# Attention, router and expert block: expert bias sums, weight load order and the inverse deviation of the expert tail

### What is the reference?

```python
def _moe(x, wg, w1, b1, w2, b2):            # 2048 tokens, E = 8 experts, D = 256, FF = 1024
    gates = jax.nn.softmax(xf @ wg, axis=-1)
    idx = jnp.argmax(gates, axis=-1)
    ...                                      # place of each token in its expert, at most cap = 256
    disp = jnp.zeros((E * cap, D), x.dtype).at[slot].set(xf, mode='drop')
    h = jnp.einsum('ecd,edf->ecf', disp, w1) + b1[:, None, :]
    y = jnp.einsum('ecf,efd->ecd', h, w2) + b2[:, None, :]
    return jnp.where(keep[:, None], gate_val[:, None] * y[slot], 0.0)

x = x + cross_attention(layernorm(x), ctx)   # 77 context rows
h = layernorm(x)
y1 = _ln(h + _mha(h), ln1_g, ln1_b)
y2 = _ln(y1 + _moe(y1), ln2_g, ln2_b)        # _ln: (x - mu) * rsqrt(var + eps) * g + b
out = x + y2
```

### What was edited?

- UNITS moves folding units forward: 28 units instead of 32 are left for the last step, and expert 5 is finished in step 8 before its last gap.
- The bias sums of experts 0 to 4 follow the second gap of their step. That of expert 5 is made in step 8, that of expert 6 in the last step before its last gap (16 units), and only that of expert 7 behind the steps. The last three go through bank TB.
- b1 is loaded as 64 values for each partition (32 KB) and broadcast to 32 columns in the matmul, instead of being loaded padded to 32 columns (1 MB). All 32 rows of a group then hold the sum, b2 is loaded to 32 rows, and the matrix of ones becomes one of 1/32.
- In the tail the bias matmuls of experts 0 and 1 come first and that of e + 2 follows the matmuls of expert e; before, five came first.
- The deviation in the tail is Sqrt on ScalarE and the inverse `reciprocal` on VectorE. VectorE's order of operations for neighbouring experts changes with it. One Sqrt on a scratch value stands ahead of the tail.
- Token numbers are kept as integers in the dispatched rows, so the conversion (`toki`) goes.
- GpSimd issues the scatter of tile 6 at the end of step 8 instead of in the last step, and that of tile 7 ahead of `without_expert(6)` instead of behind it.

```diff
...
-UNITS = [(8, 8, 0), (2, 5, 2), (2, 5, 2), (2, 5, 2), (2, 3, 4), (2, 5, 2), (3, 5, 2), (2, 5, 2), (0, 12, 4), (9, 7, 16)]
...
+UNITS = [(8, 8, 0)] + [(2, 6, 2)] * 5 + [(2, 5, 2)] * 2 + [(2, 10, 4), (8, 4, 16)]
...
         x_ft = arena[:, 0:4096].rearrange("p (j c n) -> p j c n", j=NJ, c=2)
-        b1pad = arena[:, 4096:6144].rearrange("p (t e m) -> p t e m", t=FT, e=E)
         wn_sb = arena[:, 6144:7168].rearrange("p (w c d) -> p w c d", w=2, c=2)
...
         disp_f = disp[:, :, :].rearrange("p t w -> p (t w)")
+        disp_i, tok_i = disp[:, :, :].bitcast(I32), cst[:, C_TOK:C_TOK + T].bitcast(I32)
+        slots_i = arena[:, :].bitcast(I32).rearrange("p (e s w) -> p e s w", e=E, s=2)
         zero = disp[:, T - 2:T, :].rearrange("p t w -> p (t w)")
...
         b12p = sb("b12p", [P, E, D])
+        b1c = sb("b1c", [P, FT, E])
...
         placec = sb("placec", [P, 32], BF16)
-        c256, ones = sb("c256", [P, P]), sb("ones", [P, P])
+        c256, c32 = sb("c256", [P, P]), sb("c32", [P, P])
         onesb, before = sb("onesb", [P, P], BF16), sb("before", [P, P], BF16)
...
         rs = {n: sb(f"rstd_{n}", [P, 2, L]) for n in "xhyb"}
-        mvz, rsz, nmr = sb("mv_z", [P, E, 2, 2]), sb("rstd_z", [P, E, 2]), sb("nmr", [P, E, 2])
-        toki = sb("toki", [P, E, 2], I32)
+        mvz, sdz, rsz, nmr = sb("mv_z", [P, E, 2, 2]), sb("dev_z", [P, E, 2]), sb("rstd_z", [P, E, 2]), sb("nmr", [P, E, 2])
...
             sp.dma_start(rows[:, :, :].rearrange("p r d -> p (r d)"), rows_in.partition_broadcast(P)).then_inc(s_rows, 16)
-            sp.dma_start(b1pad.rearrange("p t e m -> p (t e m)"), b1p).then_inc(s_b1, 16)
+            sp.dma_start(b1c[:, :, :].rearrange("p t e -> p (t e)"), b1t).then_inc(s_b1, 16)
             sp.dma_start(ring[:, 1].rearrange("p w t d -> p (w t d)"), w12in[1]).then_inc(s_w[1], 16)
...
             sp.wait_ge(s_zb, 1)
-            sp.dma_start(b12p[0:1, :, :].rearrange("p e d -> p (e d)"), b2).then_inc(s_b2, 16)
+            sp.dma_start(b12p[0:32, :, :].rearrange("p e d -> p (e d)"), b2.partition_broadcast(32)).then_inc(s_b2, 16)
             sp.wait_ge(s_zero, 1)
...
                 pool.wait_ge(s_var[n], j + 1)
-                if n == "z":
-                    var, dst = mvz[:, j, :, 1], rsz[:, j, :]
-                else:
-                    var, dst = mv[n][:, j % 2, :, 1], rs[n][:, j % 2, :]
+                var, dst = mv[n][:, j % 2, :, 1], rs[n][:, j % 2, :]
                 if j:
...
             pool.memset(onesb[:, :], 1.0).then_inc(s_const, 1)
-            pool.memset(ones[:, :], 1.0).then_inc(s_const, 1)
+            pool.memset(c32[:, :], 1.0 / 32).then_inc(s_const, 1)
             pool.wait_ge(s_tri, 1)
...
             pool.memset(b12p[:, :, :], 0.0).then_inc(s_zb, 1)
-            pool.memset(zero, 0.0).then_inc(s_zero, 1)
+            pool.memset(zero, 0.0).then_inc(s_zz, 1)
+            pool.wait_ge(s_zz, 1)
+            pool.memset(disp_i[:, T - 2:T, TOK], NTOK).then_inc(s_zero, 1)
             for k in range(NJ + 3):
...
                     rstd("x", k + 1)
-                if 3 <= k < NJ + 2:
+                if 3 <= k < NJ + 1:
                     if k == 3:
...
                         pool.wait_ge(s_cst, 16)
-                        pool.tensor_copy(disp[:, :, TOK], tokc).then_inc(s_tok, 1)
+                        pool.tensor_copy(disp_i[:, :, TOK], tok_i).then_inc(s_tok, 1)
                         pool.wait_ge(s_tok, 1)
                     scatter(k - 3)
-                if k >= 3:
-                    if k < NJ + 2:
+                if 3 <= k < NJ + 1 or k == NJ + 2:
+                    if k < NJ + 1:
                         pool.wait_ge(s_y1, k - 1)
...
                     kept_rows(k)
+                if NJ <= k < NJ + 2:
+                    scatter(k - 2)
                 if k == NJ + 1:
-                    scatter(k - 2)
+                    without_expert(k - 3)
                 if 2 <= k < NJ + 2:
...
-            rstd("z", 0)
-            rstd("z", 1)
             for e in range(E):
-                if e + 2 < E:
-                    rstd("z", e + 2)
                 pool.wait_ge(s_zo, e + 1)
...
                     c = (e * 2 + s) * D
-                    pool.indirect_dma_start(out=out_rows, out_offset=bass.IndirectOffsetOnAxis(ap=toki[:, e, s:s + 1], axis=0),
+                    pool.indirect_dma_start(out=out_rows, out_offset=bass.IndirectOffsetOnAxis(ap=slots_i[:, e, s, TOK:TOK + 1], axis=0),
                                             in_=zo[:, c:c + D], in_offset=None,
...
-            for e in range(E + 3):
-                if e < E:
-                    act.wait_ge(s_xeTp, e + 1)
-                    copy(xeT[:, e % 4].rearrange("p c n -> p (c n)"), xeT_banks[e % 3][:, :], s_xeT)
-                if e >= 3:
-                    z_norm(e - 3)
+            def xeT_copy(e):
+                act.wait_ge(s_xeTp, e + 1)
+                copy(xeT[:, e % 4].rearrange("p c n -> p (c n)"), xeT_banks[e % 3][:, :], s_xeT)
+            def z_deviation(e):
+                act.wait_ge(s_var["z"], e + 1)
+                act.activation(sdz[:, e, :], mvz[:, e, :, 1], ACT.Sqrt, bias=epst[:, 0:1]).then_inc(s_sd, 1)
+            act.wait_ge(s_eps, 2)
+            act.activation(nmr[:, 0, :], mhalf[:, :], ACT.Sqrt, bias=epst[:, 0:1], scale=-1.0).then_inc(s_sd, 1)
+            for e in range(3):
+                xeT_copy(e)
+            for e in range(E):
+                z_deviation(e)
+                if e + 3 < E:
+                    xeT_copy(e + 3)
+                z_norm(e)
...
                 dve.wait_ge(s_bp, e + 1)
-                dve.tensor_tensor(b12p[:, e, :], PP[:, 1, 0:D], b12p[:, e, :], ALU.add).then_inc(s_b12, 1)
+                dve.tensor_tensor(b12p[:, e, :], PP[:, 1, 0:D] if e < E - 3 else TB[:, 0:D], b12p[:, e, :], ALU.add).then_inc(s_b12, 1)
...
                     route(k - 2)
-                done = (sum(sum(u) for u in UNITS[:k]) + sum(UNITS[k][:1])) // 16
-                if added < done:
+                done = (sum(sum(u) for u in UNITS[:k]) + sum(UNITS[k][:2])) // 16
+                if 1 <= k <= NJ and added < min(done, E - 3):
                     if added == 0:
...
                     setup_bo2()
+                if k == NJ:
+                    b12_add(E - 3)
                 if k >= 2:
                     stats_b(k - 2)
-            while added < E:
-                b12_add(added)
-                added += 1
+            b12_add(E - 2)
+            b12_add(E - 1)
...
                     c = (e * 2 + s) * D
-                    dve.scalar_tensor_tensor(zt[:, c:c + D], ye_banks[e % 5][:, s * D:(s + 1) * D], slots[:, e, s, GATE:GATE + 1],
+                    last = dve.scalar_tensor_tensor(zt[:, c:c + D], ye_banks[e % 5][:, s * D:(s + 1) * D], slots[:, e, s, GATE:GATE + 1],
                                              slots[:, e, s, 0:D], ALU.mult, ALU.add)
-                dve.tensor_scalar(toki[:, e, :], slots[:, e, :, TOK], float(NTOK), None, ALU.add).then_inc(s_z, 1)
+                last.then_inc(s_z, 1)
...
+            def inverse_deviation(e):
+                dve.wait_ge(s_sd, e + 2)
+                dve.reciprocal(rsz[:, e, :], sdz[:, e, :]).then_inc(s_rs["z"], 1)
...
                     expert_sum(e)
+                if 1 <= e <= E:
+                    inverse_deviation(e - 1)
+                if e < E:
+                    sum_stats(e)
+                if 1 <= e <= E:
+                    minus_mean_rstd(e - 1)
                 if e >= 2:
                     gained(e - 2)
-                if 1 <= e <= E:
-                    minus_mean_rstd(e - 1)
                 if e < E:
-                    sum_stats(e)
+                    sum_variance(e)
                 if e >= 2:
                     expert_out(e - 2)
-                if e < E:
-                    sum_variance(e)
...
                     pe.wait_ge(s_bo2, 2)
+                else:
+                    pe.wait_ge(s_b12, e)
+                b = PP[:, 1, 0:D] if e < E - 3 else TB[:, 0:D]
                 for t in range(FT):
                     g = t % 4
-                    last = pe.matmul(PP[32 * g:32 * (g + 1), 1, 0:D], b1pad[:, t, e, :], ring[:, e % 2, 1, t, :], start=(t < 4), stop=(t >= 4),
+                    last = pe.matmul(b[32 * g:32 * (g + 1), :], b1c[:, t, e:e + 1].broadcast_to([P, 32]), ring[:, e % 2, 1, t, :], start=(t < 4), stop=(t >= 4),
                                      tile_position=(0, 32 * g))
...
                     attended(k)
-                finished = gap(k, 0)
+                gap(k, 0)
                 if k >= 2:
...
                     x1_rep(k + 1)
-                if done_b < finished:
+                finished = gap(k, 1)
+                if 1 <= k <= NJ and done_b < min(finished, E - 3):
                     if k >= 2:
                         pe.wait_ge(s_r, k - 1)
-                    if done_b:
-                        pe.wait_ge(s_b12, done_b)
                     b12_sums(done_b)
```

(55 more changed lines are left out.)

### Where does the old version spend its time?

How to read it: one execution, slowest core, us unless ns; L and a number is a source line. 1 busy time by engine, 2 the same in 40 slices (tenths; PEclk the granted TensorE clock), 3 DMA queues, 4 the chain that set the end, 5 groups by cost and what they waited for, 6 DMA issues and landing times.

```text
span 250.8 us, 3341 instructions
## 1 busy us (share of the span) xinstructions
PE 202.5 (81%) x1042; PEld 157.5 (63%) x1042; DVE 154.6 (62%) x501; ACT 63.9 (25%) x169; POOL 125.2 (50%) x198
## 2 busy tenths in 40 slices
PE   2769999999998997898998995899955988995000
PEld 2548887686785776776876874768644836873000
DVE  0442032959989899799899899684740012987730
ACT  2010103133342152251332341322211002552310
POOL 1614022223387577476676665672673000388884
PEclk9968959999999999999999998999995999999555
DMA  6999999560002823003804811038186548002101
GB/s 188 373 384 416 425 413 394 185 285 0 0 1 86 292 88 126 3 0 118 341 5 128 332 43 64 0 84 352 49 286 211 175 122 340 4 23 84 58 27 57
DMA packets 11691, 41.12 MB, mean 164 GB/s; under 512 B 1726, under 2 KB 4818, under 8 KB 10265
## 3 DMA queue, kind: packets, MB, share of 16 engines
q1 hardware_dynamic: 9058, 35.45, 38.3%
q0 software_dynamic: 2096, 5.05, 5.3%
q10 hardware_dynamic: 520, 0.42, 0.6%
HBM read 29.64 MB, written 12.62 MB: 168 GB/s over the span
## 4 chain that ended last, share of the span: by engine, by line
PE 56%; DVE 16%; POOL 9%; issue 9%; DMA 6%; ACT 2%; POOLq 1%; SPq 0%; DVEq 0%
PE psW L861 16%; PE psTB L767 6%; PE psP L838 5%; POOL out_x L364 4%; PE psQ L811 4%; PE psKV L831 3%; DMA ring<-in_w12in 3%; PE psP L872 3%; PE psTA L792 3%; PE psTB L786 2%; DVE xres L516 2%; PE psTB L774 2%; DMA x_sb<-in_x_tok 2%; PE psV L819 2%; DVE disp L582 2%
## 5 line engine op out<-in xcount | busy, mean ns | idle before, releaser
L861 PE MATMUL psW<-ring 128*128 128x256 f32 x256 | 65.4, 404 | 5.4 <-DMA ring<-in_w12in 5.4
L861 PEld LDWEIGHTS psW<-ring 128*128 128x128 f32 x256 | 50.6, 203 | 15.8 <-DMA ring<-in_w12in 6.2
L767 PE MATMUL psTB<-arena,wc 128*128 128x256 f32 x64 | 15.7, 388 | 5.6 <-DVE xres L516 4.6
L300 POOL DMA_INDIRECT slot_rows<-disp,slot x16 | 16.3, 1016 | 6.5 <-issue 4.6
L364 POOL DMA_INDIRECT out_x<-disp,toki x16 | 16.5, 1032 | 4.2 <-issue 4.2
L257 POOL TENSOR_TENSOR disp<-xres,rows 128x512 f32<-128x512 f32 x8 | 10.2, 1270 | 14.7 <-DVE o_sb L555 13.4
L811 PE MATMUL psQ<-win_sb,hT 128*128 128x256 f32 x64 | 16.4, 401 | 0.7 <-ACT hT L376 0.7
L767 PEld LDWEIGHTS psTB<-arena,wc 128*128 128x128 f32 x64 | 11.6, 189 | 7.9 <-issue 5.3
L251 POOL TENSOR_TENSOR vareps_z<-mv_z,epst 128x2 f32<-128x2 f32 x8 | 3.5, 432 | 25.7 <-DVE mv_z L725 25.6
L263 POOL TENSOR_TENSOR hb<-h_sb,bo 128x512 f32<-128x512 f32 x8 | 10.1, 1266 | 12.2 <-DVE bo L657 11.6
L838 PE MATMUL psP<-wo_sb,oT 128*128 128x264 f32 x64 | 16.1, 395 | 0.0
(11 more groups left out here) (162 smaller groups left out, 434.6 us busy)
## 6 DMA issues: line engine op xcount, KB each, us to landing
ring<-in_w12in SPq DMA_DIRECT2D x8, 2048.0 KB, 8.1
slot_rows<-disp SPq DMA_DIRECT2D x8, 514.0 KB, 23.2
arena<-slot_rows SPq DMA_DIRECT2D x7, 514.0 KB, 6.1
out_x<-x_sb SPq DMA_DIRECT2D x8, 256.0 KB, 7.9
arena<-in_x_fm SPq DMA_DIRECT2D x1, 1536.0 KB, 20.6
x_sb<-in_x_tok SPq DMA_DIRECT2D x1, 1536.0 KB, 23.4
arena<-in_b1p SPq DMA_DIRECT2D x1, 1024.0 KB, 14.9
win_sb<-in_win SPq DMA_DIRECT2D x1, 768.0 KB, 11.9
```

Of the source, the lines that this page charges most:

```text
L300: pool.indirect_dma_start(out=xdisp, out_offset=bass.IndirectOffsetOnAxis(ap=slot[:, l, j:j + 1], axis=0), in_=disp[:, l * NJ + j, :], in_ ...
L767: last = pe.matmul(TB[:, h * L * P:(h + 1) * L * P], wc[:, c, h * P:(h + 1) * P], x_ft[:, j, c, :], start=(c == 0), stop=(c == 1))
L861: mm = pe.matmul(AC[:, c * D:(c + 1) * D], ring[:, e % 2, 0, t, c * P:(c + 1) * P], ring[:, e % 2, 1, t, :], start=(t == 0), stop=(t == 7))
```

### How fast was the old version?

| What | us |
|---|---|
| median of 3 runs (lowest, highest) | 254.4 (251.99, 255.1) |
| the profiled execution's own time | 252.66 |
| its span in the profile | 250.8 |
| PE busy, VectorE busy, GpSimd busy | 202.5, 154.6, 125.2 |
| PE busy in the stretch from 181 to 191 us | 4.63 |
| PE busy in the stretch from 212 to 229 us | 17.00 |

### What happened to the run time?

Change in run time: -5.9%.

The changed kernel took 238.57 us as the median of 4 runs (237.79 to 239.51), the kernel before 253.45 us (251.99 to 255.1): a ratio of 0.9413, 95% interval 0.9331 to 0.9494, or 14.9 us less. The forecast was 237.5 us, between 233 and 242.

A forecast was written before the change was run, and what follows sets the result against it. Two stretches set the end: TensorE's wait and serial work before the expert tail, and GpSimd's queue in the tail. 13 + 4 = 17 us off 254.4, start and steps net near zero: 237.5 us, between 233 and 242.

The forecast's parts named there:

- The term of the head: Before the expert tail: earlier last weight load removes a 5.4 us wait and some serial work; first expert's transposes 13 us earlier.
- then held by the slots: End of the head: first expert's transposes, near 194.5 us, would wait for its slots, issued at 191.6 us, needing 3.0 us.
- The term of the tail: Expert tail: GpSimd relieved of Sqrt and reciprocal, period 3.95 to 3.1 us, tail 43 to about 39 us: 4 us.
- net near zero in start and steps: Start and steps 1 to 8: up to 2.8 us added work, partly in idle time, against about 2 us given back.
- The 2 us from the load: Start: 1 MB less ahead of the x loads gives back about 2 us.
- The cost in the steps: Steps 1 to 8: four units and one more bias sum add up to 2.8 us, partly in TensorE's idle time.
- The rival of ScalarE: Tail: alternating Sqrt with Identity and Copy raises the period from 3.1 to 5.3 us; no gain, 254.5 us; no separate chance.

### Why the forecast held, and where one of its terms did not

**Main cause.** The kernel got 14.9 us faster (253.45 to 238.57 us, ratio 0.9413). The largest part, about half, is that TensorE no longer stands idle for the last weight load ahead of the expert tail, nor runs slowed behind that wait. Before, the load was issued at 182.36 us, TensorE waited 5.37 us for it, and the 32 matmul records behind it took 9.33 us, in a stretch whose granted clock was 0.77. After, the load was issued at 176.13 us and the records took 7.17 us with no wait. With nothing but this load held back until the last tile's places were known, the wait was 5.48 us, the records took 8.77 us, and the kernel took 245.16 us: 6.6 of the 14.9 us gone (5.7 by the ratios to the kernel before). The Trainium skill, in TensorE: Matmul & The Clock Gate, section "Part 1: The HAM clock gate", says that TensorE's clock is gated by how busy the engine has lately been. The trace agrees: behind the wait the granted clock, a mix of 1.2 and 2.4 GHz, was 0.77 on average, and without the wait it was 1.00 from 181 to 203 us. The second part is the expert tail, 3.65 us shorter.

To say where time went, the span is cut in four: the start, up to the transposes of the first tile's h; the steps, up to those of the last tile's h; the head, up to the first expert's transposes; and the tail.

**The term of the head.** The forecast put the first expert's transposes 13 us earlier, by the wait, four folding units, one bias sum and three bias matmuls. They came 9.55 us earlier by the clock of the span (198.19 against 207.74 us) and 13.6 us earlier measured against the last tile's h, as start and steps were 4 us longer. Of the 13.6 us the late load accounts for 7.1 us and the three biases for 2.6 us (with five biases ahead of the first transposes again the head was 2.58 us longer). The other 3.9 us were not tried alone. Four units of 0.43 us, a bias sum of 1.07 us and the two idle stretches of 0.55 and 0.59 us around the last sums of before come to as much, but TensorE's wait for the last tile's expert choice, 0.42 us before and 1.65 us after, stands against them, so that this is an estimate. The step "then held by the slots" was wrong: the slots were there at 195.0 us and TensorE came for them at 198.2 us, since everything had moved back by 4 us.

**The term of the tail.** The forecast said that GpSimd, with scatters and inverse deviation in one queue, set a period of 3.95 us, that it would become 3.1 us, and that the tail would shrink from 43 to about 39 us. It went from 43.06 to 39.41 us, and the cause was the one named: with the inverse deviation put back on GpSimd in the changed kernel the tail was 42.72 us, so its removal gave 3.3 us. Three things on the way were not as said. First, the 3.95 us held for only three of the seven periods; from first sum to last the gain was 1.1 us, and the other 2.5 us came behind the last sum, where GpSimd's queue still held nine scatters and two inverse deviations before, and eight scatters after. Second, three biases moved into the tail cost 1.7 us there of the 2.6 us that they gave ahead of it, since before they were moved the first two periods were about 2.25 us and not 3.1 us; with five biases first the changed kernel took 238.0 us, no worse than 238.57. Third, with the inverse deviation on GpSimd and five biases first, both as before the change, the tail was still 41.11 us, 1.95 us less than before. That is left for VectorE's new order and the dropped conversion, not tried by themselves; the rows point at GpSimd's add of the inverse deviation, which took 0.64 us beside a VectorE multiply before and 0.22 us in the new order. That one gain and one cost of about 2 us, neither foreseen, cancelled is luck.

**The term that failed: net near zero in start and steps.** The forecast set up to 2.8 us for the units and the sum moved into steps 1 to 8, partly hidden, against about 2 us from 1 MB less to load ahead of x. TensorE's rows of the kernel before:

```profile
9.13 1.99 PE L767 MATMUL psTB<-arena,wc 128*128 128x256 f32 x8 [1.05 <-DVE wc L626]
...
34.61 1.09 PE L792 MATMUL psTA<-cst,h_sb 128*128 128x128 f32 x4
```

```profile
159.27 0.60 PE L792 MATMUL psTA<-cst,h_sb 128*128 128x128 f32 x4
```

and of the kernel after:

```profile
9.32 3.78 PE L783 MATMUL psTB<-arena,wc 128*128 128x256 f32 x8 [0.71 <-DVE wc L635]
...
36.59 1.09 PE L808 MATMUL psTA<-cst,h_sb 128*128 128x128 f32 x4
```

```profile
163.29 0.60 PE L808 MATMUL psTA<-cst,h_sb 128*128 128x128 f32 x4
```

The 2 us from the load never came. The start was 34.61 us before and 36.59 us after; and where the changed kernel's start fell on the lower of its two values, as in the profile with five units left out and in the one with the tail's two changes undone, it was 34.40 and 34.69 us, no shorter than before. The load of x from the third tile on landed in 18.2 us instead of 20.6 us, but nothing waits for it; VectorE's only wait for x is for the first tile, 7.47 us before and 7.66 us after.

The cost in the steps did come. From the first tile's h to the last tile's it is 124.66 us before and 126.70 us after, 2.04 us more, for four units and one bias sum more in between, some 2.7 us of TensorE's work. So part was hidden, as said, but less than a third. With five units left out of these steps it was 124.39 us; of that gain 1.21 us lies ahead of the first unit left out, where the granted clock differed (0.50 against 1.00 from 36 to 40 us), and only 1.10 us behind it, for 2.2 us of units.

The sum with measured terms is 13.6 + 3.65 - 2.0 = 15.2 us, where the forecast had 17 and the medians say 14.9.

**The rival of ScalarE.** It wanted a price for Sqrt alternating with Identity and Copy. None shows. ScalarE's table loads in the kernel after:

```profile
L382 ACT ACT_TABLE_LOAD x1 | 1.3, 1283 | 2.9 <-issue 2.9
L484 ACT ACT_TABLE_LOAD x1 | 1.3, 1283 | 0.0
```

One of 1.28 us belongs to the start, the other to the Sqrt on the scratch value, and it ran while TensorE did its biases. Each later Sqrt took 0.28 us. The Trainium skill, in ScalarE: Activation LUTs, section "Table sets: the hidden batching unit", says that the cheap functions, copy and identity among them, are in every set. By that only one switch is needed here; the trace agrees. The Trainium skill, same page, section "What ACT_TABLE_LOAD costs", gives a drain of about 1.38 us for a switch; here Sqrt began at 197.38 us, 0.01 us after the load's end at 196.09 + 1.28 us, so the measurement shows no drain and decides.

### What carries over to other kernels?

Where an engine waits for a load and is short of work at that point, look first for what holds back the load's issue: here it was a small sum that freed the buffer one step late, and the wait of 5.4 us cost about a third more than its length in lost clock (1.6 and 2.2 us in the two cases seen). Work moved out of the serial end into steady steps is not free because an engine's digits there show gaps; here some 2.7 us of it made the steps 2.0 us longer. Its price can be read by leaving some of it out, but stretch by stretch: with five units of 0.43 us left out the steps were 2.3 us shorter, and more than half of that lay ahead of the first unit left out. And a queue that has both the stores and a link of the chain behind it (GpSimd's scatters and inverse deviation) is better relieved of the link, after which the next engine's own work sets the period (VectorE, 2.97 to 3.03 us).

### What did the runs show of the hardware?

The first eight matmuls on x took 1.99 us in three profiles and 3.40 to 3.78 us in five, and one of them up to 797 ns against a median of 379 ns, while the granted clock of the stretch from 10 to 12 us was reported as 1.00 in both kinds. In the same five the granted clock from 36 to 40 us was 0.50, in the other three 0.67 to 1.00. What decides between the two was not found; it moves the end by about 2 us, more than some of the changes looked at here.

GpSimd's add of 128x2 elements took between 194 and 721 ns in the tail of the kernel before, though its work is the same each time; the four long ones (0.64 to 0.72 us) lie beside VectorE's multiply of two SBUF tiles.
